# Earlier slots for the side work of the last two batches in a gated cross-attention kernel

## The chip, the core and the metric

The kernel runs on one core of a Trainium2 chip. The metric is the device time of one execution in microseconds (us); a time given for a kernel is the median of several runs. The core's engines run their own instruction streams and meet only at semaphores: TensorE (PE in the rows; PEld is its weight load), VectorE (DVE), ScalarE (ACT), GpSimd (POOL) and SyncE (SP), which issues the transfers.

## The reference, cut to what matters

Two gated cross-attention blocks over 8 batches of 56 tokens, each against its own context of 1500 rows; between them and behind them a feed-forward part. The change is in the second block:

```python
sim = einsum('bhid,bjd->bhij', q, k)              # 16 heads of 64, one k and v for all heads
out = einsum('bhij,bjd->bhid', softmax(sim), v).reshape(b, n, 1024) @ Wo
ff = xn @ Wff1
out = out + silu(ff[..., 512:]) * ff[..., :512] @ Wff2       # the "gates"
x = x + tanh(g_xattn[1]) * out                               # the "outputs"
# then, on the layer norm of x (norm), rounded to 8 bits (rounding):
h = silu(depthwise_conv1d(bit_linear(x, w1)))                # first "products", convolution over the tokens
x = x + tanh(g_ffn[1]) * bit_linear(h, w2)
```

## The kernel before, in words

The tokens of the 8 batches lie in four groups of two batches (112 rows each). The first three groups (batches 0 to 5) are "near" (`PARTS[0]`), the last one (batches 6 and 7) is "far" (`PARTS[1]`): the near groups can go on with output, norm, rounding and convolution while the attention of batch 7 still runs, and the far group can't begin before it has ended.

The order of all work is written out by hand. Each batch `s` has 24 slots `p`, and every engine walks the same slots with its own part of the work, so a slot number sets a place in each engine's stream, not a time. In slot `p` TensorE (`attend`, L1784) multiplies one score tile two slots ahead (`scores`, two matmuls, L1645 and L1647), after that the items of a table (a row maximum L1608, the transposed maxima L1618), then in every fourth slot the products with the values for two key tiles (`values`, L1675), then whatever a slot table names. ScalarE takes the exponential of a score tile (L1408) into `P` or, for half of the tiles, into the memory of `w2` ("w" in the rows). The denominators are sums over key tiles: GpSimd adds the tiles of the first half of the columns, VectorE those of the second half (both `add_tile`, L437, 11 additions for each batch), and TensorE sums over the partitions (`sums`, L1687, in slot 2 of the next batch, into bank 7). VectorE then inverts in four pieces (`invert`, L809, slots 3 to 6) and scales (`scale`, L816, slot 6), which signals `normed`.

The slot tables that matter here (lines 47 to 50):

- `GATE_AT`: the slots of batch 6 in which TensorE makes the four gate products (L1706, L1707), two banks each. ScalarE (tanh, L1338) and VectorE (L958, L959) follow one slot later. Gate 0 waits until batch 5 is scaled, since it writes into that batch's accumulator (bank 6); gates 1 and 3 wait for the gate before (`ff_silu`); gate 2 writes banks 0 and 1 and waits for the last row maximum (`max_taken`).
- `OUT_AT`: the slots of batch 7 in which TensorE makes the outputs of the three near groups (`output1`, L2021, 4 gate products and 8 with `wo`). The third one signals `out1_done`.
- `STATS_AT`, `QUANTISED_AT`: the slots of batch 7 in which VectorE takes the near statistics (`token_statistics`, L965 to L715), and, after GpSimd has made the reciprocal root (`token_rstd`, L619 to L624, placed behind its second tile), norms (`token_maxima`, L721, L978, L971, L972), scales and rounds (`token_rounded`, L984) and clips (`token_clipped`, L990, L992; signals `xq_ready`).
- `LIN_AT`: the slot of batch 7 in which TensorE transposes the rounded near tokens (`quantised_tokens`, L1713; it waits for `xq_ready`). The four near products (`lin1`, L1720) follow in the next four slots, each one after that slot's scores and values. The other engines' slots hang on the same number:

```python
if p == LIN_AT:                                    # TensorE
    quantised_tokens(0)
elif LIN_AT < p <= LIN_AT + FC:
    lin1(0, p - LIN_AT - 1)
if LIN_AT + 3 <= p < LIN_AT + 3 + FC:              # VectorE, near_tail
    conv_left(p - LIN_AT - 3, 0)
if LIN_AT + 4 <= p < LIN_AT + 4 + FC:
    conv_right(p - LIN_AT - 4, 0)
if LIN_AT + 6 <= p < LIN_AT + 6 + FC:
    silu(p - LIN_AT - 6, 0)
```

ScalarE copies the transposed tokens in slot `LIN_AT + 1` (L1344), takes the convolution's middle tap (`centre`, L1349) in the four slots from `LIN_AT + 2` and its tanh (`conv_tanh`, L1355) in the four from `LIN_AT + 5`; what falls behind slot 23 is done after the loop. VectorE's taps are L1003 and L1010, its silu L1017. Behind the loop TensorE finishes batch 7 (the last values, the sums L1687 and L1692), turns the near hidden rows back (`hidden_back`, L1728), and makes the far output, from where the far group's own chain (norm, rounding, products, convolution, second products) runs to the end.

Of the kernel before, what the change touches and what calls it, by code (L numbers as in the profile page):

```python
# [20 lines left out]
B, S, D = 8, 56, 128  # L21
# [22 lines left out]
ADDED_BY_POOL = (1, 2, 3, 4, 5)  # L44
TRIPLE, SINGLE = 3 * S, S
WORD_OF_ONES = struct.unpack("<f", b"\x80\x3f\x80\x3f")[0]
OUT_AT = (0, 2, 4)
GATE_AT, GATE_BANKS = ((B - 2, 9), (B - 2, 12), (B - 2, 15), (B - 2, 18)), ((7, 6), (7, 6), (0, 1), (0, 1))
PARTS = (slice(0, 3), slice(3, 4))
STATS_AT, QUANTISED_AT, LIN_AT = 6, (9, 10, 11), 17  # L50
LIN_BANKS, TOKENS_BANK = ((7, 0, 1, 5), (1, 0, 7, 5)), (1, 5)
RSTD_TILE = 2
RING_S, RING_P, RING_OWN = 3, (8, 12), 6
# [146 lines left out]
def build(nc, t, out):  # L200
    ctx = ExitStack()
    with ctx:
# [1361 lines left out]
        def _(pe):  # L1564
# [219 lines left out]
            def attend(A, L, s, par, output):  # L1784
# [4 lines left out]
                for p in range(NH2):  # L1789
# [25 lines left out]
                    if L.n == 0 and isinstance(s, int) and s == B - 1 and p == KV_WEIGHTS_AT[1]:  # L1815
# [4 lines left out]
                             "kv_weights")  # L1820
                    if L.n == 1 and s == B - 1 and p in OUT_AT:
                        output(OUT_AT.index(p))
                    if L.n == 0 and s == B - 2:
# [247 lines left out]
```

How the kernel before makes its waits and increments, by code:

```python
def need(eng, sem, value):  # L149
    if isinstance(value, int) and value <= 0:
        return
    eng.wait_ge(sem, value)
# [292 lines left out]
        @block.sync  # L446
# [13 lines left out]
            fetch(0)  # L460
            for r in range(3):
                load(wq0[:, :, r, :], t["wqT"].rearrange("d (g n) -> d g n", g=4), w_in, "w_in")
                load(bq0[32 * r:32 * r + 32, :], t["L0_xattn_bq"].rearrange("(g p) -> p g", p=32), w_in, "w_in")
            load(qmask[:], t["c_qmask"], w_in, "w_in")
            load(wvT[:], t["wvT"], v_in, "v_in")
            load(mmask1[:], t["c_mmask1"], v_in, "v_in")
            fetch(1)
            sp.wait_ge(E["qm_zero"], 1)
            for g in range(4):
                sp.wait_ge(E["q0_masked"], g + 1)
                sp.wait_ge(E["q0_stacked"], g + 1)
# [6 lines left out]
                need(sp, A0["klo_ready"], NCH * (b + 1))  # L480
                need(sp, A0["scores"], NH2 * (b - 1))
                for g in range(4):
                    sp.dma_start(KS[64:96, par, g, 0:NK], klo[par][32 * g:32 * g + 32, :]).then_inc(A0[f"klo_stacked{par}"], 16)
                for g in range(4):
                    for r in range(2):
                        sp.dma_start(KS[32 * r:32 * r + 32, par, g, 0:NK], khi[par][32 * g:32 * g + 32, :])\
                            .then_inc(A0[f"khi_stacked{par}"], 16)
            stack(0)
            sp.wait_ge(A0["vproj"], NCH)
            fetch(2)
# [75 lines left out]
            fetch1(2)  # L569
            fetch1(3)
            sp.wait_ge(A0["scores"], NH2 * B)
            fetch_stats(4)
```

## Time and profile before

| | us |
|---|---|
| median of 3 runs (601.22 to 602.98) | 601.81 |
| profiled execution, its own time | 601.46 |
| its span, first to last instruction | 599.9 |
| TensorE busy (90% of the span) | 538.6 |
| VectorE busy (77%) | 460.3 |
| ScalarE busy (55%) | 332.3 |
| GpSimd busy (34%) | 204.9 |

Times in the rows count from the start of the span. Batch 6 of the second block has its slots from about 504 to 534 us, batch 7 from about 534 to 570 us; 1.6 us of the execution's time lie outside the span.

### The profile page before, as it was taken

How to read it: one execution, taken by the hardware profiler on the slowest of the kernel's cores; microseconds unless marked ns; L12 is line 12 of the kernel's file. 1: busy time of each engine (PE TensorE's matmuls, PEld its weight loads, DVE VectorE, ACT ScalarE, POOL GpSimd, SP SyncE). 2: the span in 40 equal slices, each digit the busy share in tenths (PEclk: the TensorE clock that was granted, in tenths of full speed). 3: DMA queues.
4: the chain of work that ended last, by engine and by line, in shares of the span. 5: the costliest groups of instructions: out<-in, count | busy, mean ns of one | idle time of the engine just before them, and what ended most of it. 6: DMA issues, size and time to landing. Idle time of an engine off the chain costs nothing.

```text
span 599.9 us, 12168 instructions
## 1 busy us (share of the span) xinstructions
PE 538.6 (90%) x4454; PEld 318.6 (53%) x4454; DVE 460.3 (77%) x1044; ACT 332.3 (55%) x727; POOL 204.9 (34%) x244
## 2 busy tenths in 40 slices
PE   4768999999999888997997999999999999899854
PEld 2336566676677666897943335353535353345333
DVE  5877778778875876668686788888888888657884
ACT  2435676777785884445465464646455555343334
POOL 1400000000000308623102746667676767544410
PEclk9789999999999999999998999999999999999895
DMA  5341513635567523236220001010100000000000
GB/s 145 80 122 36 136 56 80 192 109 102 173 170 164 175 77 82 64 76 141 65 65 2 0 14 51 15 53 13 52 14 2 13 2 14 0 2 0 1 1 15
DMA packets 40499, 38.63 MB, mean 64 GB/s; under 512 B 16785, under 2 KB 32505, under 8 KB 40441
## 3 DMA queue, kind: packets, MB, share of 16 engines
q1 hardware_dynamic: 40440, 37.87, 24.1%
q8 instruction: 35, 0.57, 0.4%
q14 instruction: 24, 0.19, 0.1%
HBM read 26.42 MB, written 0.23 MB: 44 GB/s over the span
## 4 chain that ended last, share of the span: by engine, by line
PE 72%; DVE 18%; issue 4%; ACT 4%; POOL 2%; DVEq 0%; ACTq 0%; POOLq 0%
PE bank L1675 13%; PE bank L1608 10%; PE bank L1597 6%; DVE mxc L766 6%; PE bank L1645 6%; PE bank L1663 6%; PE bank L1647 5%; PE bank L1640 5%; PE bank L1902 4%; PE bank L1590 3%; PE bank L1915 2%; ACT P L1408 2%; PE bank L1983 2%; PE bank L2021 2%; DVE rsum L809 1%
## 5 line engine op out<-in xcount | busy, mean ns | idle before, releaser
L766 DVE TENSOR_REDUCE mxc<-bank 128x1 f32<-128x500 f32 x336 | 213.9, 668 | 70.1 <-PE bank L1608 67.2
L1408 ACT ACTIVATE P<-bank 125x448 f32<-125x448 f32 x240 | 122.6, 545 | 63.1 <-PE bank L1647 42.7
L437 POOL TENSOR_TENSOR partial<-w,partial 125x448 f32<-125x448 f32 x68 | 79.4, 1190 | 13.9 <-ACT w L1408 10.9
L656 POOL TENSOR_TENSOR MB<-mx,mmask 128x224 bf16<-128x224 f32 x16 | 9.6, 599 | 216.9 <-DVE mx L772 182.5
L1640 PE MATMUL bank<-QS,KS 128*128 128x224 bf16 x384 | 66.0, 263 | 4.8 <-ACT P L1408 3.1
L1645 PE MATMUL bank<-QS,KS 128*128 128x448 bf16 x192 | 69.3, 361 | 0.9 <-ACT QB L1330 0.9
L1647 PE MATMUL bank<-QB,KS 128*128 128x448 bf16 x192 | 68.5, 357 | 0.0
L1608 PE MATMUL bank<-KS,QS 128*128 128x500 bf16 x168 | 62.3, 378 | 4.3 <-DVE mxc L766 4.2
L1408 ACT ACTIVATE w<-bank 125x448 f32<-125x448 f32 x96 | 49.7, 545 | 28.2 <-PE bank L1647 27.2
L437 POOL TENSOR_TENSOR partial<-P,partial 125x448 f32<-125x448 f32 x39 | 48.7, 1257 | 4.3 <-ACT P L1408 3.1
L1640 PEld LDWEIGHTS bank<-QS,KS 128*128 128x128 bf16 x384 | 32.6, 99 | 29.2 <-ACT P L1408 10.3
L1675 PE MATMUL bank<-P,values 125*64 125x448 f32 x192 | 43.1, 556 | 0.0
L1675 PE MATMUL bank<-w,values 125*64 125x448 f32 x192 | 42.5, 548 | 0.6 <-ACT w L1408 0.6
L1645 PEld LDWEIGHTS bank<-QS,KS 128*128 128x128 bf16 x192 | 19.0, 99 | 43.1 <-issue 22.1
L1489 ACT ACTIVATE O<-bank,b 128x336 f32<-128x336 f32 (+1 forms) x64 | 25.5, 447 | 25.6 <-PE bank L1915 25.2
L1608 PE MATMUL bank<-halves,QB 128*128 128x500 bf16 x84 | 32.3, 395 | 8.0 <-DVE mxc L766 7.6
L1663 PE MATMUL bank<-P,values 125*32 125x168 f32 (+1 forms) x1152 | 38.8, 263 | 0.0
L1902 PE MATMUL bank<-w,O 128*112 128x128 f32 x256 | 32.6, 283 | 4.1 <-DVE moe L1163 4.1
L1608 PE MATMUL bank<-partial,QB 128*128 128x500 bf16 x84 | 31.9, 390 | 4.0 <-DVE mxc L766 4.0
L1663 PEld LDWEIGHTS bank<-P,values 125*32 125x32 f32 x1152 | 29.7, 109 | 10.2 <-issue 4.1
L1590 PE MATMUL bank<-xT,wkT 128*128 128x500 f32 x48 | 27.4, 656 | 7.5 <-DMA xT<-in_ctxT 7.5
L1902 PEld LDWEIGHTS bank<-w,O 128*112 128x112 f32 x256 | 30.5, 185 | 5.1 <-DVE moe L1163 5.0
(218 smaller groups left out, 914.1 us busy)
## 6 DMA issues: line engine op xcount, KB each, us to landing
xT<-in_ctxT SPq DMA_DIRECT2D x16, 750.0 KB, 4.4
KS<-halves SPq DMA_DIRECT2D x48, 93.8 KB, 2.6
KS<-partial SPq DMA_DIRECT2D x32, 93.8 KB, 2.4
ctxN<-in_ctx SPq DMA_DIRECT2D x4, 750.0 KB
QS<-in_ctx SPq DMA_DIRECT2D x4, 750.0 KB
w<-in_L_ffn_w SPq DMA_DIRECT2D x2, 1024.0 KB
KS<-O SPq DMA_DIRECT2D x16, 93.8 KB, 2.2
KS<-KS SPq DMA_DIRECT2D x8, 187.5 KB, 2.6
```

The lines of the kernel that those rows point to most:

```text
L437: unit.tensor_tensor(SP[:, half, :], a, other, ALU.add).then_inc(A[f"sum{half}"], 1)
L766: nc.vector.tensor_reduce(mxc[:, rt * NCH + j:rt * NCH + j + 1], bank[(c + par) % 2][:, 0:CH], AX.X, ALU.max)\
L1408: nc.scalar.activation(probabilities(L, k), score_bank[k % RING_S][0:KT, 0:HALF], ACT.Exp, scale=scale)\
L1590: nc.tensor.matmul(side_bank(bk, kind, par)[:, 0:CH], wkT[:], xT[:, par, c * CH:c * CH + CH], start=True, stop=True).then_inc(A["kproj"], 1)
L1597: last = nc.tensor.matmul(side_bank(bk, kind, par)[0:KT, k * 128:k * 128 + 128], xT[:, par, kk:kk + KT], wvT[:] if kind == "V" else wkv[:] ...
L1608: nc.tensor.matmul(bank[(c + par) % 2][:, 0:CH], (QM if L.n == 0 else QS)[:, bass.ds(b, 1), rows].rearrange("p o n -> p (o n)"), khi[par][ ...
L1640: last = nc.tensor.matmul(dst[:, j * 224:j * 224 + 224], KS[:, par, g, keys], QS[:, bass.ds(b, 1), g * 224:g * 224 + 224].rearrange("p o n ...
L1645: nc.tensor.matmul(dst[:, 0:HALF], main_keys(b)[:, keys], QS[:, bass.ds(b, 1), cols].rearrange("p o n -> p (o n)"), start=True, stop=False)
L1647: last = nc.tensor.matmul(dst[:, 0:HALF], low_keys(b)[:, keys], QB[:, bass.ds(b, 1), cols].rearrange("p o n -> p (o n)"), start=False, sto ...
L1663: last = nc.tensor.matmul(acc_bank[par][32 * g:32 * g + 32, lo:lo + n_], VS0[:, par, t_, g, first:first + 32], probabilities(L, 2 * t_ + h ...
L1675: last = nc.tensor.matmul(acc_bank[par][rows, 0:n_], KV[:, 1 + b % 3, t_, :], p, start=(t_ == 0), stop=(t_ == NT - 1), tile_position=(0, L ...
L1902: last = nc.tensor.matmul(bank[6][0:RT, k * 128:k * 128 + 128], hT[:, r % 2, c, i * RT:i * RT + RT], w2[:, e, c, :], start=(k == 0 and c = ...
```

## The change

Five numbers of the slot tables change; no instruction is added or removed. Outputs of batch 7: slots 0, 2, 4 become 0, 1, 2. Gates of batch 6: slots 9, 12, 15, 18 become 7, 11, 15, 19. The near statistics go from slot 6 to 4, norm, rounding and clipping from slots 9, 10, 11 to 7, 8, 9, and the transposed near tokens from slot 17 to 15, and with them the four near products and the convolution on the three engines.

```diff
-OUT_AT = (0, 2, 4)
-GATE_AT, GATE_BANKS = ((B - 2, 9), (B - 2, 12), (B - 2, 15), (B - 2, 18)), ((7, 6), (7, 6), (0, 1), (0, 1))
+OUT_AT = (0, 1, 2)
+GATE_AT, GATE_BANKS = ((B - 2, 7), (B - 2, 11), (B - 2, 15), (B - 2, 19)), ((7, 6), (7, 6), (0, 1), (0, 1))
 PARTS = (slice(0, 3), slice(3, 4))
-STATS_AT, QUANTISED_AT, LIN_AT = 6, (9, 10, 11), 17
+STATS_AT, QUANTISED_AT, LIN_AT = 4, (7, 8, 9), 15
```

The first place is TensorE's stream at the start of batch 7, as a piece of the difference (L1645 and L1647 are one score tile, L1687 the sums of batch 6, L2021 one near output in two rows).

```order
 L1647 MATMUL bank<-QB,KS 128x448
 L1675 MATMUL bank<-w,values 64x448 x4
-L1687 MATMUL bank<-partial,ones 64x448 x2
-L1645 MATMUL bank<-QS,KS 128x448
-L1647 MATMUL bank<-QB,KS 128x448
 L2021 MATMUL bank<-wff,w 112x128 x4
 L2021 MATMUL bank<-wo,O 112x128 x8
-L1645 MATMUL bank<-QS,KS 128x448
-L1647 MATMUL bank<-QB,KS 128x448
+L1687 MATMUL bank<-partial,ones 64x448 x2
 L1645 MATMUL bank<-QS,KS 128x448
 L1647 MATMUL bank<-QB,KS 128x448
```

The second output now stands ahead of the sums of batch 6, and the third one two score tiles sooner than it did.

The second place is VectorE's stream in the first slots of batch 7, before and then after (L809 and L816 finish batch 6, L437 are additions of tiles of batch 7, L965 to L715 the near statistics, L721 the norm).

```order
L809 RECIPROCAL rsum<-bank 128x112 x3
L437 TENSOR_TENSOR partial<-P 125x448
L809 RECIPROCAL rsum<-bank 128x112
L816 TENSOR_TENSOR O<-bank,rsum 128x8x56
L965 SCALAR_TENSOR_TENSOR x<-bank,tgates,x 112x384
L710 BN_STATS st<-x 112x6 x3
L713 BN_AGGR sm<-st 112x2 x3
L715 TENSOR_SCALAR sm<-sm 112x3
L437 TENSOR_TENSOR partial<-P,partial 125x448
L437 TENSOR_TENSOR partial<-w,partial 125x448
L721 TENSOR_SCALAR z<-x,sm 112x128 x3
```

Now:

```order
L809 RECIPROCAL rsum<-bank 128x112 x2
L965 SCALAR_TENSOR_TENSOR x<-bank,tgates,x 112x384
L710 BN_STATS st<-x 112x6 x3
L713 BN_AGGR sm<-st 112x2 x3
L715 TENSOR_SCALAR sm<-sm 112x3
L809 RECIPROCAL rsum<-bank 128x112
L437 TENSOR_TENSOR partial<-P 125x448
L809 RECIPROCAL rsum<-bank 128x112
L816 TENSOR_TENSOR O<-bank,rsum 128x8x56
L437 TENSOR_TENSOR partial<-P,partial 125x448
L721 TENSOR_SCALAR z<-x,sm 112x128 x3
```

Two reciprocals, the scaling and two additions now stand between the statistics and the norm, where two additions stood.

The third place is TensorE's stream around the transposed near tokens (L1713) and the first near products (L1720), before and then after.

```order
L1645 MATMUL bank<-QS,KS 128x448
L1647 MATMUL bank<-QB,KS 128x448
L1675 MATMUL bank<-P,values 64x448 x4
L1713 MATMUL bank<-ident,moe 128x112 x3
L1645 MATMUL bank<-QS,KS 128x448
L1647 MATMUL bank<-QB,KS 128x448
L1720 MATMUL bank<-zT,bw 128x336
```

Now:

```order
L1645 MATMUL bank<-QS,KS 128x448
L1647 MATMUL bank<-QB,KS 128x448
L1713 MATMUL bank<-ident,moe 128x112 x3
L1645 MATMUL bank<-QS,KS 128x448
L1647 MATMUL bank<-QB,KS 128x448
L1720 MATMUL bank<-zT,bw 128x336
L1645 MATMUL bank<-QS,KS 128x448
L1647 MATMUL bank<-QB,KS 128x448
L1675 MATMUL bank<-P,values 64x448 x4
L1720 MATMUL bank<-zT,bw 128x336
```

The values of key tiles 6 and 7 and two score tiles moved from ahead of the transposed tokens to behind them, the values between the first and the second near product.

## Rows read from the trace of the kernel before

**Rows 1.** The page, part 4: shares of the chain that ended last, by engine.

```profile
PE 72%; DVE 18%; issue 4%; ACT 4%; POOL 2%; DVEq 0%; ACTq 0%; POOLq 0%
```

**Rows 2.** Timeline of TensorE, batch 6: start, length, line, operation, count [idle before <-releaser].

```profile
510.83 0.37 PE L1608 MATMUL bank<-KS,QS 128*128 128x500 bf16 x1
...
518.07 1.02 PE L1706 MATMUL bank<-zT,wff 128*128 128x448 f32 x2 [0.92 <-DVE w L959]
...
524.21 1.02 PE L1706 MATMUL bank<-zT,wff 128*128 128x448 f32 x2 [0.84 <-DVE mxc L766]
```

**Rows 3.** Timeline of VectorE, batch 6.

```profile
511.41 0.62 DVE L816 TENSOR_TENSOR O<-bank,rsum 128x448 f32<-128x448 f32 x1
```

**Rows 4.** Timeline of TensorE, start of batch 7.

```profile
540.34 0.36 PE L1645 MATMUL bank<-QS,KS 128*128 128x448 bf16 x1
...
540.73 1.04 PE L2021 MATMUL bank<-wff,w 128*112 128x128 f32 x8
...
543.35 0.35 PE L1645 MATMUL bank<-QS,KS 128*128 128x448 bf16 x1
```

**Rows 5.** Timeline of VectorE, batch 7.

```profile
540.46 2.28 DVE L809 RECIPROCAL rsum<-bank 128x112 f32<-128x112 f32 x3 [4.32 <-PE bank L1687]
...
546.93 0.62 DVE L965 SCALAR_TENSOR_TENSOR x<-bank,tgates,x 112x384 f32<-112x384 f32 x1 [2.02 <-PE bank L2021]
...
551.59 2.59 DVE L721 TENSOR_SCALAR z<-x,sm 112x128 f32<-112x128 f32 x3 [1.38 <-POOL sm L624]
...
558.07 0.63 DVE L437 TENSOR_TENSOR partial<-w,partial 125x448 f32<-125x448 f32 x1
```

**Rows 6.** Lines L990 and L992: duration ns min/median/max, first and last start.

```profile
L990 DVE TENSOR_SCALAR z<-z x2: 228/757/1286, 558.6 to 583.8; 112x384 f32<-112x384 f32 x1, 112x128 f32<-112x128 f32 x1
...
L992 DVE TENSOR_SCALAR moe<-z,sm x4: 273/280/1098, 559.9 to 584.1; 112x128 f32<-112x128 f32 x4
```

**Rows 7.** Timeline of GpSimd, batch 7.

```profile
548.89 1.30 POOL L619 TENSOR_TENSOR sm<-sm,powers 112x3 f32<-112x3 f32 x1 [5.89 <-DVE sm L715]
...
559.82 1.13 POOL L437 TENSOR_TENSOR partial<-w,partial 125x448 f32<-125x448 f32 x1
```

**Rows 8.** GpSimd, window 558.3 to 559.5.

```profile
558.09 1.58 POOL L437 TENSOR_TENSOR partial<-P,partial 125x448 f32<-125x448 f32 x1
```

**Rows 9.** Timeline of TensorE, second half of batch 7.

```profile
557.18 1.72 PE L1675 MATMUL bank<-P,values 125*64 125x448 f32 x8
561.48 0.51 PE L1713 MATMUL bank<-ident,moe 112*128 112x112 f32 x3 [2.57 <-DVE moe L992]
...
562.51 1.49 PE L1720 MATMUL bank<-zT,bw 128*128 128x336 f32 x2
...
571.19 0.97 PE L1675 MATMUL bank<-w,values 125*64 125x448 f32 x4 [0.62 <-ACT w L1408]
...
573.60 1.52 PE L1728 MATMUL bank<-ident,w 128*112 128x128 f32 x12
```

**Rows 10.** Window 562 to 566: length, busy (x) of five engines, granted clock, DMA.

```profile
562.00:566.00 4.00, 3.85 (x10) 1.82 (x9) 3.05 (x6) 2.05 (x5) 0.82 (x1) 0.57 0.02 4
```

**Rows 11.** Timeline of ScalarE, end of batch 7.

```profile
569.70 0.63 ACT L1349 ACTIVATE xT<-bank,convb,convw 128x336 f32<-128x336 f32 x1 [1.73 <-PE bank L1720]
570.23 0.47 ACT L1355 ACTIVATE w<-xT 128x336 f32<-128x336 f32 x1
570.61 0.53 ACT L1408 ACTIVATE w<-bank 125x448 f32<-125x448 f32 x1
```

**Rows 12.** Timeline of VectorE, end of batch 7.

```profile
567.57 0.56 DVE L1003 SCALAR_TENSOR_TENSOR xT<-bank,convw,xT 128x330 f32<-128x330 f32 x1
...
572.20 1.34 DVE L1017 SCALAR_TENSOR_TENSOR w<-w,xT 128x336 f32<-128x336 f32 x3
573.72 1.57 DVE L809 RECIPROCAL rsum<-bank 128x112 f32<-128x112 f32 x2 [0.18 <-PE bank L1692]
```

## The prediction

> **What bounds the kernel now.** I read the page's chain first: 72% of it is TensorE and 18% VectorE [rows 1], so a change that moves work and adds none pays only where TensorE waits. Then the timelines of TensorE in the last two batches, for its waits. Batch 6 has two that the change touches: gate 1 waits 0.92 us for VectorE's part of gate 0, and gate 2 waits 0.84 us for the last row maximum [rows 2]. Batch 7 has the largest one ahead of its end: the transposed near tokens wait 2.57 us for VectorE's clipping, and near the end the last values wait 0.62 us for an exponential [rows 9]. From 573.60 us on, when the sums of batch 7 are through, the far group's chain runs alone to the end of the span, 26.3 us later (599.9 less 573.60). The change leaves that chain's order alone, so the question is when TensorE comes through the sums.
>
> Then the VectorE and GpSimd timelines, for why the clipping is late. The near statistics start at 546.93 behind the third near output, the norm at 551.59 when GpSimd's root is ready [rows 5], and the clipping ends at 561.43, just ahead of the transposes [rows 9]. Most of that time is no work: one clipping instruction took 1.10 us at worst and 0.27 at best, the wider subtraction 1.29 against 0.23 at a third of the width [rows 6]. The long one began at 559.93 while GpSimd added a tile from 559.82 to 560.95 [rows 6, 7]: these vector instructions wait until GpSimd's tile is done, and GpSimd's tile waits in turn (1.58 us in place of 1.13) where VectorE's addition began 0.02 us ahead of it [rows 5, 7, 8].
>
> **Batch 6, the gates.** Gate 0 now stands behind slot 7's row maximum, which ends at 511.20 [rows 2]; it needs batch 5 scaled, and that ends at 511.41 + 0.62 = 512.03 [rows 3]. So a new wait of 0.87 us (512.07 less 511.20, with 0.04 for the signal) stands where none was, and the scores of slots 8 and 9 are queued behind it; ScalarE has tiles in hand. Gate 1 comes four slots later in place of three, with two key tiles' values and four score tiles between: more than VectorE needs for a gate (two instructions of the scaling's shape, 0.62 each [rows 3]), so its 0.92 us goes. Gate 2 keeps its slot behind the last row maximum and its 0.84 us. Gate 3 one slot later hides behind scores. Sum: -0.05 us, with bounds of -0.9 (VectorE is through the scaling earlier) and +0.5 (its gate work crowds the last row maxima).
>
> **Batch 7, the outputs.** An output takes 2.62 us (543.35 less 540.73) and a score tile 0.39 (540.73 less 540.34) [rows 4]. The third output is two score tiles sooner, 0.77 us, so the statistics start at 546.16 in place of 546.93. But the second output now stands ahead of the sums of batch 6: their inversion starts 2.62 us later, at 543.08 in place of 540.46 [rows 5], and GpSimd's first tile with it. Two reciprocals of 0.76 fit in before 546.16; the other two do not.
>
> **The near norm.** Statistics take 1.96 us (546.93 to GpSimd's start at 548.89 [rows 5, 7]), so they end at 548.1. Before, the norm waited 1.38 us behind them for the root. Now VectorE does two reciprocals, an addition, the scaling and an addition first: 0.76 + 0.63 + 0.76 + 0.62 + 0.63 = 3.4 us [rows 3, 5], to 551.5. The root takes 2.70 (548.89 to 551.59) and is ready at 550.8, so GpSimd is already adding when VectorE's second addition comes: that one waits for the rest of a tile, 0 to 1.1 us; I take half, and the norm starts at 552.1, 0.5 later than before although its slot is two sooner. From the norm to the addition ahead of the subtraction VectorE took 6.48 us (551.59 to 558.07), GpSimd busy all along; I keep that: 558.6. After the addition (559.2) comes the one real gain. TensorE now stands at the transposes behind the scores for slot 17; the next exponential, on which GpSimd's ninth addition hangs, can't be made. GpSimd runs dry near 558.9, and subtraction and three clippings run free: 0.45 (between 0.23 at a third of the width and 1.29) + 0.8 (three at 0.27) [rows 6]. The clipping ends at 560.5, 0.9 us sooner than before. Bounds: 559.5 if the second addition slips in ahead of GpSimd's tile and the norm's instructions fall in its gaps, 561.4 (no gain) if they meet each tile head on.
>
> **TensorE around it.** It comes to the transposes at 557.18 less two score tiles, 556.4 [rows 9], and waits 4.1 us, not 2.57. What it did ahead of the wait, two score tiles and eight value matmuls (0.78 + 1.65 us), now comes behind it.
>
> **From there to the sums.** Before: 12.1 us (561.48 to 573.60), with the 0.62 us wait, which cost 0.9 with the refilling of the pipeline behind it. TensorE alone would now need 12.1 - 0.9 + 2.4 = 13.6. But the eight value matmuls now stand between the first and the second near product, and the second hangs up a chain on ScalarE and VectorE: middle tap 0.53, side taps 0.5 each (0.56 less the overlap with the next), silu 0.45, exponentials 0.53 [rows 11, 12], with each of the last exponentials now behind a tanh of the convolution. Counted from the end of the clipping: first product done at 2.5 (562.51 + 1.49 - 561.43 [rows 9]), value matmuls partly at the low clock to 5.4, second product 6.0, its middle tap 6.7, then VectorE without a gap (seven taps, two silus, two additions of tiles: 3.5 + 0.9 + 1.25 = 5.6) to 12.3, which is when the last addition is in and the sums may start; the two sums take 1.55 (573.60 - 571.19, less half of 1.72 for the values [rows 9]) and with a signal each the end is at 13.9. If the addition of tile 9 meets GpSimd's tile 10, which ScalarE lets go at about the same time, it is 0.6 later. I take 14.1, with bounds of 13.6 and 14.7.
>
> **The clock.** Behind the old wait the granted clock was 0.57 on average from 562 to 566 [rows 10]: 3.4 of those 4 us at 1.2 GHz in place of 2.4, after 2.57 us of idle TensorE and a first microsecond at the full level. That costs 1.7 us of TensorE's work and is in both counts above. The Trainium skill (TensorE: Matmul & The Clock Gate, section "Why this matters for your kernels") says that gaps in TensorE's work send it back to the low clock, a longer one the more surely; it speaks against a change that makes the gap longer. By the row the low stretch costs the same as before, 0; by the rule it could begin while TensorE still waits, and the first microsecond that ran at the full level would be slow as well: 0.5 us more, 603.3. The upper bound of 14.7 has room for this without the rule.
>
> **Sum.** Gates -0.05, clipping -0.9, from there to the sums 14.1 - 12.1 = +2.0: +1.0 us. The profiled execution took 601.46 (its span and 1.6 around it), 0.35 under the median 601.81 of the runs shown; 601.81 + 1.0 = 602.8 us. The bounds give 601.81 - 0.9 - 1.9 + 1.5 = 600.5 and 601.81 + 0.5 + 0 + 2.6 = 604.9, neither likely as all terms must go one way.
>
> **Rivals.** (1) *Slower*: GpSimd's tiles meet VectorE to the last, the clipping ends at 561.4 as before, and all that was put behind the wait is added to the end: +2.0 to +2.6, 603.8 to 604.4. For it: every one of the long vector instructions before ended with a GpSimd tile [rows 6, 7]. Against: GpSimd's supply stops with TensorE. It decides from an end of the clipping at 561.3 on. (2) *No change*: the clipping ends near 559.6 and VectorE isn't late for the sums: -1.8 + 1.5 = -0.3, 601.5. This is also the case in which the change doesn't do what it says: the slots move, the end of attention does not. For it: TensorE's work is the same in all. Against: seven taps on VectorE behind a late second product. (3) *Faster*: the clock doesn't fall behind the longer wait, or falls and comes back while TensorE stands: the first product takes half of its 1.49 us and the value matmuls run at full speed, so the second product and the chain behind it come 1.6 us sooner; with the early clipping 601.81 - 1.9 + 2.0 - 1.6 - 0.4 = 599.9. Against: 2.57 us of idle was enough for it to fall before.
>
> **Chances.** My forecast 0.50 (601.9 to 603.6), slower 0.24, no change 0.17, faster 0.09. A measurement of this kernel tells 0.3%, 1.8 us, from no change, so the forecast and rival 2 both count as the same: 0.67; 0.24 slower; 0.09 faster. The range leaves out the ends of rivals 1 and 3: 600.7 to 604.3.
>
> **What would show it.** In the profile after: gate 0 waits about 0.9 us for the scaling and gate 1 not at all; the near statistics start 0.8 us sooner, the norm not sooner; GpSimd idles and the clipping takes under 1 us in all; TensorE waits some 4 us at the transposes; the low clock behind it stands for 3 to 4 us; the first row of `hidden_back` starts about 1 us later than 573.60, less 0.05. I am wrong if the clipping ends ahead of 559.5 or not before 561.3, if the last value matmuls and sums wait longer than a microsecond, or if the granted clock holds.

## The result, and the profile after

The changed kernel takes 604.76 us (median of 14 runs) against 601.95 us for the kernel before (14 runs beside it). The ratio, estimated from all the runs and not from the two medians, is 1.0037, with a 95% interval of 1.0025 to 1.0049: slower, by a little more than the 0.3% that I had named as the least that can be told from no change. A second set gave 1.0048 (1.0031 to 1.0066). Forecast were 602.8 us and a loss of 1.0 us; measured are about 2.2 to 2.9 us.

The single times of each kernel are spread over 2 to 4 us, whereas the two profiles that I have of the changed kernel agree within 0.3 us in the stretch that the change touches. So beside the ratios I use one length read from each profile: from the row maximum of batch 6 that waits 0.51 us (slot 5, at 508.09 in the trace before, ahead of all that is changed) to the first row of `hidden_back`. I call it the stretch. Before it is 65.5 us (508.09 to 573.60), after 67.4 (507.68 to 575.11), and 67.7 in a second profile of the changed kernel: 1.9 to 2.2 us more. Behind it the span goes on for 26.3 us in both (599.9 and 601.4 less these starts), and for 26.2 to 26.4 us in every profile below. Its first row, before and then after:

```profile
508.09 0.39 PE L1608 MATMUL bank<-KS,QS 128*128 128x500 bf16 x1 [0.51 <-DVE mxc L766]
```

```profile
507.68 0.38 PE L1608 MATMUL bank<-KS,QS 128*128 128x500 bf16 x1 [0.51 <-DVE mxc L766]
```

The timeline of TensorE in the changed kernel, batches 6 and 7 (start, length, line, operation, count, idle before and what ended it):

```profile
511.77 0.99 PE L1706 MATMUL bank<-zT,wff 128*128 128x448 f32 x2 [0.97 <-DVE O L816]
...
517.26 0.92 PE L1706 MATMUL bank<-zT,wff 128*128 128x448 f32 x2
...
523.60 1.02 PE L1706 MATMUL bank<-zT,wff 128*128 128x448 f32 x2 [0.77 <-DVE mxc L766]
...
541.79 0.97 PE L1687 MATMUL bank<-partial,ones 125*64 125x448 f32 x4
...
559.95 0.82 PE L1713 MATMUL bank<-ident,moe 112*128 112x112 f32 x3 [3.78 <-DVE moe L992]
...
561.31 1.48 PE L1720 MATMUL bank<-zT,bw 128*128 128x336 f32 x2
...
563.46 2.55 PE L1675 MATMUL bank<-P,values 125*64 125x448 f32 x8
565.94 0.83 PE L1720 MATMUL bank<-zT,bw 128*128 128x336 f32 x2
...
572.47 0.97 PE L1675 MATMUL bank<-w,values 125*64 125x448 f32 x4 [0.63 <-ACT w L1408]
...
575.11 1.52 PE L1728 MATMUL bank<-ident,w 128*112 128x128 f32 x12
```

Gate 0 waits 0.97 us for the scaling, gate 1 not at all, gate 2 0.77 us: the wait has changed its place, as against [rows 2]. The transposes wait 3.78 us in place of 2.57 [rows 9]. Behind them eight value matmuls take 2.55 us where the same eight took 1.72 ahead of the transposes in the kernel before, and the last values still wait 0.63 us for an exponential.

The timeline of VectorE in batch 7, which answers to [rows 5, 6]:

```profile
542.81 1.57 DVE L809 RECIPROCAL rsum<-bank 128x112 f32<-128x112 f32 x2 [7.91 <-PE bank L1687]
545.91 0.62 DVE L965 SCALAR_TENSOR_TENSOR x<-bank,tgates,x 112x384 f32<-112x384 f32 x1 [1.53 <-PE bank L2021]
...
550.50 1.49 DVE L437 TENSOR_TENSOR partial<-P,partial 125x448 f32<-125x448 f32 x1
551.91 2.49 DVE L721 TENSOR_SCALAR z<-x,sm 112x128 f32<-112x128 f32 x3
554.44 0.55 DVE L978 TENSOR_REDUCE sm<-z 112x3 f32<-112x384 f32 x1
...
558.83 0.35 DVE L990 TENSOR_SCALAR z<-z 112x384 f32<-112x384 f32 x1
559.22 0.68 DVE L992 TENSOR_SCALAR moe<-z,sm 112x128 f32<-112x128 f32 x3
...
572.69 0.61 DVE L437 TENSOR_TENSOR partial<-w,partial 125x448 f32<-125x448 f32 x1
```

The two reciprocals begin 2.35 us later than in [rows 5], the statistics 1.0 us sooner (0.6 of it lies ahead of batch 7), and the second addition, ahead of the norm, takes 1.49 us in place of 0.62. So the norm starts 0.3 us later by the clock of the trace although its slot is two sooner. Subtraction and clipping take 0.35 and 0.68 us; before they took 1.29 and 1.49.

The timeline of GpSimd in the same stretch, to [rows 7, 8]:

```profile
550.37 3.95 POOL L437 TENSOR_TENSOR partial<-w,partial 125x448 f32<-125x448 f32 x3
...
555.76 2.40 POOL L437 TENSOR_TENSOR partial<-P,partial 125x448 f32<-125x448 f32 x2 [0.17 <-POOL partial L437]
563.97 1.60 POOL L437 TENSOR_TENSOR partial<-w,partial 125x448 f32<-125x448 f32 x1 [5.80 <-ACT w L1408]
```

GpSimd begins its third tile at 550.37, 0.13 us ahead of VectorE's addition, which must wait for it. It runs dry at 558.16 and gets its next tile 5.80 us later: that is why subtraction and clipping run free.

Windows of 1 us in the changed kernel (length, busy of PE, PEld, DVE, ACT, POOL, then the granted clock):

```profile
557.00:558.00 1.00, 0.00 (x0) 0.00 (x0) 1.00 (x2) 0.00 (x0) 0.96 (x1) 1.00 0.00 0
558.00:559.00 1.00, 0.00 (x0) 0.00 (x0) 0.97 (x3) 0.00 (x0) 0.17 (x1) 0.67 0.00 0
...
565.00:566.00 1.00, 1.00 (x7) 0.28 (x3) 0.00 (x0) 0.00 (x0) 0.57 (x1) 0.92 0.00 0
```

The clock falls to 1.2 GHz (granted 0.50) near 558.3, when TensorE has stood idle since 556.2 and still waits, and is back near 565.2. That is 6.8 us at the low level, 5.2 of them behind the wait; before it was 3.4 us [rows 10], all of them behind the wait.

### The profile page after: what moved, and what is told of

Same layout as the page of the kernel before. It is cut to its first block, busy times and chain, and to the rows that moved or that the text cites. A ratio compares the mean times of both kernels' runs of the same rounds, so it can differ in the third digit from the quotient of the medians.

```text
span 601.4 us, 12169 instructions
## 1 busy us (share of the span) xinstructions
PE 538.8 (90%) x4454; PEld 318.6 (53%) x4454; DVE 460.0 (76%) x1044; ACT 332.2 (55%) x727; POOL 204.5 (34%) x244
## 4 chain that ended last, share of the span: by engine, by line
PE 71%; DVE 18%; issue 4%; ACT 3%; POOL 1%; DMA 1%; SPq 0%; DVEq 0%; ACTq 0%; POOLq 0%
PE bank L1675 12%; PE bank L1608 10%; DVE mxc L766 6%; PE bank L1597 6%; PE bank L1663 6%; PE bank L1645 6%; PE bank L1647 5%; PE bank L1640 5%; PE bank L1902 4%; PE bank L1590 4%; PE bank L1915 2%; ACT P L1408 2%; PE bank L1983 2%; DVE rsum L809 2%; PE bank L2021 2%
## 5 line engine op out<-in xcount | busy, mean ns | idle before, releaser
L766 DVE TENSOR_REDUCE mxc<-bank 128x1 f32<-128x500 f32 x336 | 213.8, 668 | 68.3 <-PE bank L1608 65.4
L437 POOL TENSOR_TENSOR partial<-w,partial 125x448 f32<-125x448 f32 x68 | 79.7, 1194 | 19.2 <-ACT w L1408 16.4
L1645 PE MATMUL bank<-QS,KS 128*128 128x448 bf16 x192 | 69.4, 361 | 0.9 <-ACT QB L1330 0.9
L1647 PE MATMUL bank<-QB,KS 128*128 128x448 bf16 x192 | 68.8, 358 | 0.0
L437 POOL TENSOR_TENSOR partial<-P,partial 125x448 f32<-125x448 f32 x39 | 48.2, 1245 | 4.4 <-ACT P L1408 2.9
L1645 PEld LDWEIGHTS bank<-QS,KS 128*128 128x128 bf16 x192 | 18.9, 99 | 43.4 <-issue 22.1
L809 DVE RECIPROCAL rsum<-bank 128x112 f32<-128x112 f32 x32 | 26.6, 840 | 9.0 <-PE bank L1687 7.9
```

The source lines that it names most:

```text
L437: unit.tensor_tensor(SP[:, half, :], a, other, ALU.add).then_inc(A[f"sum{half}"], 1)
L766: nc.vector.tensor_reduce(mxc[:, rt * NCH + j:rt * NCH + j + 1], bank[(c + par) % 2][:, 0:CH], AX.X, ALU.max)\
L809: nc.vector.reciprocal(rsum[:, cols], bank[7][:, cols]).then_inc(A1["sum_rec"], 1)
L1645: nc.tensor.matmul(dst[:, 0:HALF], main_keys(b)[:, keys], QS[:, bass.ds(b, 1), cols].rearrange("p o n -> p (o n)"), start=True, stop=False)
L1647: last = nc.tensor.matmul(dst[:, 0:HALF], low_keys(b)[:, keys], QB[:, bass.ds(b, 1), cols].rearrange("p o n -> p (o n)"), start=False, sto ...
```

## The experiments

The theory after the result (A): the loss comes from slot 15 for the near products, which puts 2.4 us of TensorE's work behind a wait that ends only 0.9 us sooner (26.8 us behind the start of batch 7 in place of 27.7), and from the longer stretch at the low clock behind it; the root of the wait is VectorE standing still for GpSimd's tiles. Rivals: the gates (B), the sums of batch 6 put later by the earlier outputs (C), the order of the work alone without the clock (D), vector instructions that are slow of themselves (E), slot 15 as a loss whatever the wait (F). Each ratio below is to the kernel before, run beside the changed one; its median was 601.7 to 602.7 us in these sets.

**The change taken apart.** Three kernels carry one part each of the change against the kernel before.

Gates alone:

```diff
-GATE_AT, GATE_BANKS = ((B - 2, 9), (B - 2, 12), (B - 2, 15), (B - 2, 18)), ...
+GATE_AT, GATE_BANKS = ((B - 2, 7), (B - 2, 11), (B - 2, 15), (B - 2, 19)), ...
```

> Only the gates' slots are changed (7, 11, 15, 19), all else as before. Theory A (the loss comes from the near products at slot 15): gate 0 takes over the wait that gate 1 had, 0.9 for 0.9 us, and the time is that of before within 0.3 us. Theory B (the gates crowd the vector engine, the rest is hidden): the whole loss of about 2 us is here.

Measured: 601.41 us, ratio 0.9993 (0.9979 to 1.0008); the stretch is 65.4 us, 0.1 less than before. TensorE's timeline:

```profile
513.46 0.99 PE L1706 MATMUL bank<-zT,wff 128*128 128x448 f32 x2 [0.98 <-DVE O L816]
...
562.57 0.51 PE L1713 MATMUL bank<-ident,moe 112*128 112x112 f32 x3 [2.57 <-DVE moe L992]
...
574.74 1.52 PE L1728 MATMUL bank<-ident,w 128*112 128x128 f32 x12
```

Gate 0 has the wait, the transposes wait 2.57 us as before, and theory B falls.

Near products alone:

```diff
-STATS_AT, QUANTISED_AT, LIN_AT = 6, (9, 10, 11), 17
+STATS_AT, QUANTISED_AT, LIN_AT = 6, (9, 10, 11), 15
```

> Only the near transposes and products go to slot 15; outputs, statistics and norm stay as before. Theory A: the wait at the transposes grows to 3.5 to 4 us, the value matmuls of key tiles 6 and 7 come behind it at the low clock, and the loss is all of the change's, 2 us or somewhat more (ratio 1.003 to 1.005). Theory C (the earlier outputs and statistics lose by putting the sums of batch 6 later): no loss here, ratio 1.000.

Measured: 603.95 us, ratio 1.0036 (1.0019 to 1.0053), the stretch 67.7 us. TensorE's timeline:

```profile
560.60 0.82 PE L1713 MATMUL bank<-ident,moe 112*128 112x112 f32 x3 [4.23 <-DVE moe L992]
...
575.76 1.52 PE L1728 MATMUL bank<-ident,w 128*112 128x128 f32 x12
```

This one number carries the whole loss. The wait is 4.23 us, it lies ahead of the same work as in the changed kernel, and the low clock that begins in it is 6.8 us long as there.

Outputs, statistics, norm and rounding alone:

```diff
-OUT_AT = (0, 2, 4)
+OUT_AT = (0, 1, 2)
-STATS_AT, QUANTISED_AT, LIN_AT = 6, (9, 10, 11), 17
+STATS_AT, QUANTISED_AT, LIN_AT = 4, (7, 8, 9), 17
```

> Outputs at slots 0 to 2 and statistics, norm and rounding two slots sooner, near products left at slot 17, gates as before. Theory A: the norm does not start sooner, GpSimd goes on adding tiles through the clipping, the wait at the transposes stays at 2.5 to 3 us and the time is that of before within 0.6 us. Theory C: the loss of about 2 us is here.

Measured: 601.65 us, ratio 0.9993 (0.9977 to 1.0009), the stretch 65.6 us. VectorE's timeline:

```profile
548.79 0.62 DVE L965 SCALAR_TENSOR_TENSOR x<-bank,tgates,x 112x384 f32<-112x384 f32 x1 [1.53 <-PE bank L2021]
...
554.80 2.48 DVE L721 TENSOR_SCALAR z<-x,sm 112x128 f32<-112x128 f32 x3
...
561.72 1.28 DVE L990 TENSOR_SCALAR z<-z 112x384 f32<-112x384 f32 x1
563.04 0.68 DVE L992 TENSOR_SCALAR moe<-z,sm 112x128 f32<-112x128 f32 x3
```

GpSimd's ninth addition, and TensorE's transposes:

```profile
561.21 1.58 POOL L437 TENSOR_TENSOR partial<-w,partial 125x448 f32<-125x448 f32 x1
```

```profile
563.77 0.51 PE L1713 MATMUL bank<-ident,moe 112*128 112x112 f32 x3 [2.25 <-DVE moe L992]
```

Statistics two slots sooner, and the clipping still ends 2.25 us too late for TensorE at slot 17. The three clippings run free here too (0.68), since GpSimd ends its ninth addition at 562.79 and the tile for the next one stands behind TensorE's wait; the subtraction still meets a tile and takes 1.28. Theory C falls.

**The clock.** Matmuls whose result is never read fill TensorE's wait, so that it is busy while VectorE finishes (the added `wait_ge` lets batch 6 be done with bank 7, which they write). In the changed kernel:

```diff
 if p == LIN_AT:
+    pe.wait_ge(A1["normed"], B - 1)
+    for _ in range(18):
+        nc.tensor.matmul(bank[7][:, 0:HALF], main_keys(s)[:, 0:128], QS[:, s, 0:HALF], start=True, stop=True)
     quantised_tokens(0)
```

> The changed kernel, with 18 added matmuls of 128x448 (3.5 us of TensorE, their result is never read) ahead of the transposes at slot 15, where TensorE waits 3.8 us. Theory A with the clock (low clock behind the wait costs 2.6 us of TensorE's work in the profile after): the granted clock stays at its full level through the transposes, products and values, and 1.5 to 2.5 us come back (ratio near 1.000). Theory D (the clock is no part of it, only the order of the work is): the time is that of the changed kernel, ratio 1.004, or worse if the fill ends late.

Measured: 601.66 us, ratio 0.9992 (0.9978 to 1.0005). TensorE's timeline:

```profile
556.34 3.57 PE L1814 MATMUL bank<-QS,KS 128*128 128x448 bf16 x18
560.28 0.51 PE L1713 MATMUL bank<-ident,moe 112*128 112x112 f32 x3 [0.38 <-DVE moe L992]
...
562.46 1.72 PE L1675 MATMUL bank<-P,values 125*64 125x448 f32 x8
...
570.65 0.97 PE L1675 MATMUL bank<-w,values 125*64 125x448 f32 x4 [0.63 <-ACT w L1408]
...
573.28 1.52 PE L1728 MATMUL bank<-ident,w 128*112 128x128 f32 x12
```

The granted clock is 1.00 from 556 to 566, eight value matmuls take 1.72 us again, and the stretch is 65.3 us, 2.2 less than in the changed kernel. Useless work brings the whole loss back. That alone doesn't say that the order is free of blame, since the kernel before had a low stretch as well; so the same with 12 matmuls at slot 17 of the kernel before.

> The kernel before, with 12 added matmuls of 128x448 (2.3 us, result never read) ahead of the transposes at slot 17, where TensorE waits 2.57 us. It splits the loss of the changed kernel in two. If the loss is the clock alone, the two filled kernels come out alike, near 601.5 us. If the order at slot 15 costs something of itself, this one gains the 1.7 us that the 3.42 us at the low clock cost (ratio 0.997) and stands 1 us or more under the filled changed kernel.

Measured: 600.08 us, ratio 0.9965 (0.9949 to 0.9981). TensorE's timeline:

```profile
558.82 2.44 PE L1814 MATMUL bank<-QS,KS 128*128 128x448 bf16 x12
561.49 0.51 PE L1713 MATMUL bank<-ident,moe 112*128 112x112 f32 x3 [0.22 <-DVE moe L992]
...
571.97 1.52 PE L1728 MATMUL bank<-ident,w 128*112 128x128 f32 x12
```

The stretch is 63.9 us, 1.6 less than before. So the filled kernels differ by 1.4 us (65.3 less 63.9), with the full clock in both. That is what the whole change costs without the low clock, its earlier clipping included; since the other parts make no difference alone, it is the price of the order at slot 15. The low clock costs 1.6 us before and 2.2 after (2.4 by the second profile of the changed kernel); the difference, about 0.6 us, is the rest of the loss. Theory D falls as it was put, since the fill did bring the time back, but the order alone makes two thirds of the loss.

**The root of the wait.** GpSimd waits with its third and later tiles of batch 7 until the near tokens are clipped, in the kernel before (and, below, in the changed one):

```diff
 if s == B - 1 and t_ == RSTD_TILE:
     token_rstd(5, PARTS[0])
+    pool.wait_ge(E["xq_ready"], 1)
```

> The kernel before, but GpSimd waits with its third to eleventh tile of batch 7 until the near tokens are clipped. Theory A (nearly all of the near norm's length is VectorE waiting for GpSimd's tiles): norm to clipping takes 4.2 us in place of 9.8, it is done near 555.8, ahead of TensorE's arrival at 558.9, the wait at the transposes and the low clock behind it vanish, and 3 to 4 us are gained (ratio 0.993 to 0.995). Rival E (the vector instructions are slow of themselves in this place): norm and clipping keep their length and the tiles put off make it slower.

Measured: 598.55 us, ratio 0.9948 (0.9930 to 0.9965), the stretch 61.2 us. VectorE's timeline:

```profile
551.90 0.86 DVE L722 TENSOR_SCALAR z<-x,sm 112x128 f32<-112x128 f32 x3 [1.39 <-POOL sm L624]
552.79 0.55 DVE L979 TENSOR_REDUCE sm<-z 112x3 f32<-112x384 f32 x1
...
553.79 0.68 DVE L985 TENSOR_SCALAR z<-z,sm 112x128 f32<-112x128 f32 x3
...
555.05 0.35 DVE L991 TENSOR_SCALAR z<-z 112x384 f32<-112x384 f32 x1
555.44 0.68 DVE L993 TENSOR_SCALAR moe<-z,sm 112x128 f32<-112x128 f32 x3
```

GpSimd's:

```profile
556.25 4.47 POOL L437 TENSOR_TENSOR partial<-w,partial 125x448 f32<-125x448 f32 x3 [4.39 <-DVE moe L993]
```

TensorE's:

```profile
557.49 1.72 PE L1676 MATMUL bank<-P,values 125*64 125x448 f32 x8
559.14 0.51 PE L1714 MATMUL bank<-ident,moe 112*128 112x112 f32 x3
...
569.62 1.52 PE L1729 MATMUL bank<-ident,w 128*112 128x128 f32 x12
```

From norm to clipping it is 4.2 us (551.90 to 556.12) in place of 9.8 [rows 5, 9]. The tokens are ready 3 us ahead of TensorE, which goes from the values to the transposes without a wait, and the low clock there is gone. (It comes at 576.5 instead, in the far group's chain, and that chain still takes 26.4 us to the end.) Theory E falls: the instructions were slow because of GpSimd's tiles. So these two engines do not meet only at semaphores, as the opening has it of all engines: here GpSimd's tiles held VectorE up without one.

> The same hold in the changed kernel. Theory A: clipping done near 555.7 against an arrival at 556.2, no wait at the transposes even at slot 15; time like that of the kernel before with the hold or up to 0.8 us less, since the convolution starts two slots sooner. Theory F (slot 15 loses of itself, whatever the wait): 2 us slower than the kernel before with the hold.

Measured: 599.25 us, ratio 0.9955 (0.9940 to 0.9970), the stretch 62.0 us. TensorE's timeline:

```profile
557.63 0.45 PE L1714 MATMUL bank<-ident,moe 112*128 112x112 f32 x3
...
568.13 0.97 PE L1676 MATMUL bank<-w,values 125*64 125x448 f32 x4 [0.82 <-ACT w L1409]
569.60 0.97 PE L1688 MATMUL bank<-partial,ones 125*64 125x448 f32 x4 [0.50 <-DVE partial L437]
...
571.26 1.52 PE L1729 MATMUL bank<-ident,w 128*112 128x128 f32 x12
```

No wait at slot 15 either, and yet 0.7 us more in the stretch than with slot 17: the last values wait 0.82 us for an exponential that stands behind the convolution's tanh, and the sums 0.50 us for VectorE's last addition. Theory F is right about a third of the loss by the stretch. The ratios point the same way (0.9955 against 0.9948), but their intervals overlap. So the order at slot 15 costs 0.7 us without the wait and 1.4 us with it.

**Versions with the hold.** Two more versions, both with the hold. The first is the kernel before with the products at slot 16:

```diff
-STATS_AT, QUANTISED_AT, LIN_AT = 6, (9, 10, 11), 17
+STATS_AT, QUANTISED_AT, LIN_AT = 6, (9, 10, 11), 16
```

> The kernel before with GpSimd's hold and the near products at slot 16 in place of 17. With the hold the clipping ends near 556.1 and TensorE comes to slot 16 near 557, so no wait. If earlier products are of use once nothing waits for them, 0.3 to 0.8 us less than with slot 17 (the last exponential is freed sooner); if the values behind the first product hang up the convolution chain as at slot 15, it lies between slots 17 and 15, 0 to 0.4 us above slot 17.

Measured: 598.87 us, ratio 0.9936 (0.9921 to 0.9951), the stretch 61.5 us. The exponential is no longer waited for, but the sums wait 1.35 us for VectorE's last addition: one wait was exchanged for another.

```profile
568.31 0.97 PE L1688 MATMUL bank<-partial,ones 125*64 125x448 f32 x4 [1.35 <-DVE partial L437]
```

The second is the changed kernel with the products back at slot 17:

```diff
-STATS_AT, QUANTISED_AT, LIN_AT = 4, (7, 8, 9), 15
+STATS_AT, QUANTISED_AT, LIN_AT = 4, (7, 8, 9), 17
```

> All of the change but the near products (which stay at slot 17), with GpSimd's hold. If the other four parts of the change are worth nothing in themselves, the time is that of the kernel before with the hold, within 0.5 us; if the earlier norm pays once the tiles are out of the way, up to 0.5 us less.

Measured: 598.44 us, ratio 0.9934 (0.9917 to 0.9951), the stretch 61.4 us: the other four parts of the change are worth nothing with the hold either. The three versions with the hold and slots 16 or 17 can't be told apart; by their ratios they beat the kernel before by 3 to 4 us.

**Once more.** The changed kernel a second time, for the spread of its times.

> The changed kernel once more. Its 14 runs lie in two clumps, 602.6 to 603.6 with a mean granted clock of 0.964 to 0.967 and 604.6 to 606.1 with 0.962, and the profile at hand is of the lower one. If the clock makes the two, a profile of the upper clump shows a longer stretch at the low level than the 6.75 us (558.33 to 565.08) in the profile at hand, and the same waits otherwise; if it is something else, the stretch is the same and another wait is longer.

Measured: 604.81 us, ratio 1.0048. The profile is of an execution of 604.08 us, 1.1 us longer than the first one, with the same wait (3.77 us) and the same 6.8 us at the low clock; 0.2 us of the difference lies in the stretch. I did not get a profile of the upper clump of its times, so the question put stays open. In the profiles of all kernels a stretch at the low clock near 40 us, far ahead of the change, is 6.8 us long in three of the twelve and 3.4 in the others, which may be what spreads the times; that was seen, not tested.

## Where the prediction was right, and where it was off

- **Gates**, -0.05 us: right. The new wait is 0.97 (forecast 0.87) for the 0.92 that went, and the part alone gives -0.1.
- **Outputs**, statistics 0.77 us sooner: too much. From the start of batch 7 (533.70 before, 533.10 after) they start at 12.8 in place of 13.2, 0.4 us sooner. I had let the lengths stay as they were. But the second output, now ahead of the sums, took 2.80 us to the sums' start at 541.79 where I had 2.62, the values ahead of it 1.66 in place of 1.55, and the sums 0.91 in place of 0.85.
- **The norm**, not sooner: right, with its mechanism. VectorE's second addition met GpSimd's third tile and took 1.49 us, and the norm starts 0.9 us later counted from the start of batch 7 (forecast 0.5).
- **GpSimd running dry**, clipping 0.9 us sooner: right. 0.35 and 0.68 us against a forecast of 0.45 and 0.8, and the clipping ends 26.8 us behind the start of batch 7 in place of 27.7.
- **The wait at the transposes**, 4.1 us: measured 3.78.
- **From the clipping to the sums**, 14.1 us with an upper bound of 14.7: this term failed in size, at 15.2 (559.90 to 575.11): +3.0 where I had +2.0. Two things were too small. The order: with full clock in both it takes 13.0 after (560.23 to 573.28) against 10.5 before (561.43 to 571.97), so +2.5, as much as the work that was moved behind the wait, where I had +2.0. And the clock, for which I took no difference: about 0.6 us. In the steps that I had counted, most of the error lies at the front: the second product was through 6.9 us behind the clipping (565.94 + 0.83), forecast 6.0, with the low clock from the transposes on. Behind it the chain of taps and additions took 6.5 us to its last addition (to 573.30), forecast 6.3. I had let the wait of the last values go; it is there in every profile but that of slot 16, only behind another instruction. It adds little here: the last values end at 573.44, and the last addition, for which the sums wait too, ends 0.14 us earlier.
- **The clock.** I weighed the Trainium skill (TensorE: Matmul & The Clock Gate, section "Why this matters for your kernels") against the row and let the row decide, with 0.5 us more by the rule. What I had worked out for the case of the rule came: the fall lay in the longer wait, while TensorE still stood, the low level stood twice as long, 6.8 us where I had 3 to 4, and about 0.6 us was lost by it.

Of the rivals, the slower one's time came (603.8 to 604.4 forecast, 604.0 to 604.7 by the two ratios on my base of 601.81) by another way than its own: the clipping did not stay at its old end. So the likeliest case had the direction and the mechanism, and a good half of the size was missing in one term. Its own band ended at 603.6 us. My range went on to 604.3 because it took in most of the slower rival's; the time by the first ratio lies in that part, the time by the second and the changed kernel's own median of 604.76 lie above it. So where the range held, that is in part luck. None of the signs by which I would have been wrong showed: the clipping ended at 559.90, the last values waited 0.63 us, and the clock did fall.

## What to carry to other kernels

A slot moved earlier on an engine that waits doesn't by itself end the wait sooner; it moves the work that lay in front of the wait behind it, and if TensorE's clock falls meanwhile, that work is done at half speed. Follow the late chain to what blocks it first: here two instruction streams that hardly needed to overlap stood in each other's way, and one wait on the engine with time to spare was worth 3 us, more than any slot that was tried. A wait filled with useless matmuls is a quick measure of what the low clock costs.

## What the runs showed of the hardware

- VectorE's `tensor_scalar` instructions from SBUF to SBUF wait for the end of a GpSimd tile that they meet: the 112x384 subtraction took 1.29 us or 0.35, one 112x128 instruction of the norm up to 1.26 or 0.34, a 112x3 one (L971) 0.60 or 0.17. Not all of its instructions do: the row maximum over the 112x384 tokens (L978, L979 with the hold) took 0.55 us beside a tile and 0.55 with GpSimd held. The other way round, GpSimd's tile took 1.58 and 1.60 us in place of 1.13 where VectorE's addition began at the same time or just ahead. The Trainium skill (SBUF — State Buffer, section "Who interferes with whom") says that the two engines share a pair of ports, which the first to issue holds for its whole instruction where VectorE's instruction needs that pair; both directions of waiting agree with it.
- The low level of TensorE's clock around the transposed near tokens was 3.4 us long in the three profiles in which TensorE had stood idle for 2.25 to 2.57 us (before, gates alone, outputs and norm alone), and 6.8 us in the three with 3.77 to 4.23 us (the changed kernel twice, near products alone). It began 1.0 to 1.8 us after TensorE had resumed in the first three and 1.1 to 1.6 us before that in the others. With the wait filled, or gone by the hold, the clock stayed at its high level there.
